# Graph attention on one core: packing moved next to the denominators, signs ahead of the packed copy, a later turn, and a prior in the copies of the sums

## The edit

In a granule TensorE did: negative sums, packing of three granules ahead, positive sums, the turn of what it had packed, denominators. Now it does: negative sums, the turn of what it packed one granule earlier, positive sums, packing, denominators. In a step ScalarE did: copy of the packed numbers, a sign, copy of the bits, a sign. Now it does: a sign, copy of the packed numbers, a sign, copy of the bits. The sums of a half block were copied by VectorE (negative) and ScalarE (positive and denominators) in the following step; now ScalarE copies all three at the end of the step in which they are done, adding a constant to each: a tiny prior (2^-60) with the mean of Wh, so that a row without an edge comes out as the mean by itself. The test for such rows, the product with the mean and its addition are gone from VectorE, as are their links. The end of the second half block moves into the comparisons of the second supertile, after the seventh of thirteen. In the last granule the positive sums are cut in two around the transposes of the denominators.

```diff
@@ -39,6 +39,7 @@
     VTOP = 32000.0
     DTOP = 16384.0
     OFF = -1.0e38
+    PRIOR = 2.0 ** -60
...
@@ -181,11 +183,12 @@
         below_act, below_dve = sem("below_act"), sem("below_dve")
         neg_ready, pos_ready = sem("neg_ready"), sem("pos_ready")
         granule_done = sem("granule_done")
-        acc_act, acc_dve = sem("acc_act"), sem("acc_dve")
+        acc_copied = sem("acc_copied")
         round_pe, round_read = sem("round_pe"), sem("round_read")
         last_den, last_neg, last_pos = sem("last_den"), sem("last_neg"), sem("last_pos")
         last_end, last_stored = sem("last_end"), sem("last_stored")
         end_c, dve_end = sem("end_c"), sem("dve_end")
+        prior_ready = sem("prior_ready")
         num_ready, elu_act, elu_out = sem("num_ready"), sem("elu_act"), sem("elu_out")
         res_in, res_done, stored = sem("res_in"), sem("res_done"), sem("stored")
         rows_pe, first_rows = sem("rows_pe"), sem("first_rows")
...
@@ -333,6 +336,10 @@
 
             make(nc.gpsimd.tensor_scalar(merge[:, :], ident[:, F:P], 1 / LO, 0.0, ALU.mult, ALU.add))
             nc.gpsimd.tensor_tensor(merge[:, :], merge[:, :], ident[:, 0:F], ALU.add).then_inc(merge_ready, 1)
+            make(nc.gpsimd.tensor_tensor(prior_d[:, :], ident[:, 0:1], ident[:, F:F + 1], ALU.add))
+            nc.gpsimd.tensor_scalar(prior_d[:, :], prior_d[:, :], PRIOR * DTOP, 0.0, ALU.mult, ALU.add)\
+                .then_inc(prior_ready, 1)
+
             for g in range(XG // 2, XG):
                 tiles = bass.ts(g, XT)
...
@@ -464,15 +471,26 @@
                         nc.scalar.activation(below_s[:, below0(c) + t, :], s_rows[:, n], ACT.Sign,
                                              bias=sd[:, 1, j:j + 1]).then_inc(below_act, 1)
 
+
+
+                def copy_acc(k, h, part):
+                    nc.scalar.activation(acc_sb[:, k, h * HB + part.start:h * HB + part.stop],
+                                         acc[k][h][:, part], ACT.Identity, bias=prior_n[:, 0:1])\
+                        .then_inc(acc_copied, 1)
+
+                def copy_den(h):
+                    nc.scalar.activation(den_sb[:, bass.ts(h, HB)], den[h][:, :], ACT.Identity,
+                                         bias=prior_d[:, 0:1]).then_inc(acc_copied, 1)
+
                 def copy_sums(b, h):
                     act.wait_ge(granule_done, b * GR + (GR - 1 + h))
-                    nc.scalar.activation(acc_sb[:, 0, bass.ts(h, HB)], acc[0][h][:, :], ACT.Copy)\
-                        .then_inc(acc_act, 1)
-                    nc.scalar.activation(den_sb[:, bass.ts(h, HB)], den[h][:, :], ACT.Copy)\
-                        .then_inc(acc_act, 1)
+                    act.wait_ge(prior_ready, 2)
+                    copy_acc(1, h, slice(0, HB))
+                    copy_acc(0, h, slice(0, HB))
+                    copy_den(h)
 
                 def exp_end(b):
-                    act.wait_ge(num_ready, b + 1)
+                    act.wait_ge(num_ready, b * 2 + 2)
                     nc.scalar.activation(elu, num, ACT.Relu, scale=-1.0).then_inc(elu_act, 1)
                     act.wait_ge(elu_act, b + 1)
                     nc.scalar.activation(elu, elu, ACT.Exp, scale=-1.0).then_inc(elu_out, 1)
...
@@ -486,10 +504,6 @@
                         compare(b, c + 1, n, places)
                     elif not last:
                         compare(b + 1, 0, 1 - n, places)
-                    if i == 0 and not first:
-                        copy_sums(b - 1, 1)
-                    if i == GR - 1:
-                        copy_sums(b, 0)
                     if i == 3 and not first:
                         exp_end(b - 1)
                     if first and h == 0 and c + 1 < XG:
@@ -498,14 +512,16 @@
                     signing = b * GR + (i + LEAD + 1)
                     pc, pq = (i + LEAD) // 2, (i + LEAD) % 2
                     sgc, sgq = (i + LEAD + 1) // 2, (i + LEAD + 1) % 2
-                    if within(packing):
-                        copy_pack(packing, pq)
                     if within(signing):
                         sign(b, sgc, 2 * sgq)
                     if within(packing):
-                        copy_bits(packing, pc % 2, pq)
+                        copy_pack(packing, pq)
+                    if i >= GR - 2 and not (last and i == GR - 1):
+                        copy_sums(b, i - (GR - 2))
                     if within(signing):
                         sign(b, sgc, 2 * sgq + 1)
+                    if within(packing):
+                        copy_bits(packing, pc % 2, pq)
 
                 sign(0, 0, 3)
                 halves_hi(0)
...
@@ -521,18 +537,17 @@
                 for b in range(NB):
                     for i in range(GR):
                         step(b, b % 2, i, first=(b == 0), last=(b == NB - 1))
-                last = NB - 1
+                act.wait_ge(last_neg, 1)
+                copy_acc(1, 1, slice(0, HB))
                 act.wait_ge(last_den, 1)
-                nc.scalar.activation(den_sb[:, bass.ts(1, HB)], den[1][:, :], ACT.Copy).then_inc(acc_act, 1)
+                copy_den(1)
                 for h in range(2):
                     if h == 1:
                         act.wait_ge(last_pos, 1)
                         for u in range(2):
-                            part = bass.ts(u, HB // 2)
-                            nc.scalar.activation(acc_sb[:, 0, bass.ts(2 + u, HB // 2)], acc[0][1][:, part], ACT.Copy)\
-                                .then_inc(acc_act, 1)
+                            copy_acc(0, 1, slice(u * HB // 2, (u + 1) * HB // 2))
                     tiles = bass.ts(h, HT)
-                    act.wait_ge(num_ready, NB + h)
+                    act.wait_ge(num_ready, (NB - 1) * 2 + h + 1)
                     nc.scalar.activation(elu[:, tiles, :], num[:, tiles, :], ACT.Relu, scale=-1.0)\
                         .then_inc(elu_act, 1)
                     act.wait_ge(elu_act, NB + h)
...
@@ -673,7 +688,7 @@
                         nc.vector.scalar_tensor_tensor(feats[:, k, tiles, F:P], feats[:, k, tiles, 0:F], -LO,
                                                        fscaled[k], ALU.mult, ALU.add).then_inc(fts, 1)
 
-                def compare(b, c, n, sums_of=None):
+                def compare(b, c, n, ended=None):
 
                     rows_are_in(v, b, n)
                     wait(v, pos_ready, (b * GR + 2 * c) * 4)
@@ -681,8 +696,8 @@
                         j = tile_of(c, t)
                         ins = nc.vector.tensor_scalar(below8[:, below0(c) + t, :], s_rows[:, n],
                                                       neg_d[:, j:j + 1], 120.0, ALU.is_le, ALU.mult)
-                        if t == by_dve(c)[7] and sums_of is not None:
-                            copy_sums(sums_of, 0)
+                        if t == by_dve(c)[6] and ended is not None:
+                            end_half(ended, 1)
                     ins.then_inc(below_dve, 1)
 
                 def unpack(b, c):
...
@@ -717,11 +732,7 @@
                                                        ALU.bitwise_and, ALU.bitwise_xor)\
                             .then_inc(pos_ready, 1)
 
-                LINKS = 15
-
-                def copy_sums(b, h):
-                    v.wait_ge(granule_done, b * GR + (GR - 1 + h))
-                    nc.vector.tensor_copy(acc_sb[:, 1, bass.ts(h, HB)], acc[1][h][:, :]).then_inc(acc_dve, 1)
+                LINKS = 8
 
                 def den_weighed(h, tiles):
...
@@ -737,37 +748,26 @@
                 def end_half(b, h):
                     def tie(ins, k):
                         ins.then_inc(end_c, 1)
-                        v.wait_ge(end_c, b * LINKS + h * 7 + k)
+                        v.wait_ge(end_c, b * LINKS + h * 4 + k)
 
                     tiles = bass.ds(b * RT + h * HT, HT)
                     v.wait_ge(round_pe, b * 2 + h + 1)
                     tie(den_weighed(h, tiles), 1)
                     tie(den_total(), 2)
-                    tie(nc.vector.tensor_scalar(no_edge[:, h, :], den_row[:, :], 0.0, None, ALU.is_equal), 3)
-                    tie(nc.vector.tensor_tensor(den_row[:, :], den_row[:, :], no_edge[:, h, :], ALU.add), 4)
-                    tie(nc.vector.reciprocal(recip[:, :], den_row[:, :]), 5)
+                    tie(nc.vector.reciprocal(recip[:, :], den_row[:, :]), 3)
                     tie(nc.vector.tensor_tensor(factors[:, :, :], row_f[:, tiles, :],
                                                 recip[:, :].unsqueeze(2).to_broadcast([P, HT, 2]),
-                                                ALU.mult), 6)
+                                                ALU.mult), 4)
                     nc.vector.tensor_tensor(ends, acc[0][h][:, :].rearrange("p (t k f) -> p t k f", t=HT, k=2),
                                             factors[:, :, :].unsqueeze(3).to_broadcast([P, HT, 2, F]),
                                             ALU.mult).then_inc(round_read, 1)
                     v.wait_ge(round_read, b * 2 + h + 1)
```

(133 more changed lines are left out.)

## What the kernel has to compute

```
h = relu(layernorm(x))                       # x: 8192 x 64, fp32
Wh = h @ W                                   # W: 64 x 64
e = leaky_relu((Wh @ a_src)[:, None] + (Wh @ a_dst)[None, :], 0.2)
scores = where(adj > 0, e, -9e15)            # adj: 8192 x 8192, int32 (268 MB)
out = x + elu(softmax(scores, axis=1) @ Wh)
```

## Where the time went without the edit

| what | value |
|---|---|
| median of three runs | 767.48 us |
| the profiled execution: its own time, its span | 766.86 us, 765.2 us |
| TensorE busy | 717.8 us (94%) |
| VectorE busy | 726.9 us (95%) |
| ScalarE busy | 679.0 us (89%) |
| DMA engines, 200 to 660 us | share 1.00 to 1.01, 402 to 406 GB/s |
| signs (ScalarE, 128 x 4096), 128 of them | 3,709 ns each |
| sums (TensorE), 2,048 matmuls | 467.2 us |
| denominators, 2,048 matmuls | 122.3 us |
| packing, 1,024 matmuls | 68.3 us |
| copy of packed numbers (ScalarE, with a bias), of sums (plain) | 684 ns, 606 ns |
| ScalarE idle for packing, 150 to 700 us | 25.7 us in 18 waits |

### Profiler output for the unedited kernel

How to read it: one execution, slowest core, us unless ns; L and a number is a source line. 1 busy time by engine, 2 the same in 40 slices (tenths; PEclk the granted TensorE clock), 3 DMA queues, 4 the chain that set the end, 5 groups by cost and what they waited for, 6 DMA issues and landing times. The chain is left out here.

```text
span 765.2 us, 14501 instructions
## 1 busy us (share of the span) xinstructions
PE 717.8 (94%) x5828; PEld 329.1 (43%) x5828; DVE 726.9 (95%) x1282; ACT 679.0 (89%) x437; POOL 41.9 (5%) x52
## 2 busy tenths in 40 slices
PE   2667998899999999999999999999999999999996
PEld 2532433354444444454444444454444444454444
DVE  4899999899999999999999999999999999999994
ACT  2999999698999899998999899998999899998802
POOL 2200000000000001000030003000000003000100
PEclk9997999999999999999999999999999999999998
DMA  9989999899999999999999999999999999999100
GB/s 241 421 344 391 387 383 379 343 376 349 394 407 421 417 372 403 420 421 383 391 410 420 418 382 404 408 421 388 392 408 421 414 392 394 406 421 396 41 14 16
DMA packets 46868, 279.46 MB, mean 365 GB/s; under 512 B 12048, under 2 KB 12176, under 8 KB 14032
## 3 DMA queue, kind: packets, MB, share of 16 engines
q1 hardware_dynamic: 44448, 270.84, 88.9%
q0 software_dynamic: 2208, 7.60, 2.7%
q10 hardware_dynamic: 144, 0.07, 0.0%
HBM read 276.33 MB, written 2.16 MB: 364 GB/s over the span
## 5 line engine op out<-in xcount | busy, mean ns | idle before, releaser
L398 ACT ACTIVATE signs<-ring,sc 128x4096 fp8e4<-128x4096 int32 x128 | 474.7, 3709 | 0.0
L1008 PE MATMUL bank<-masks,feat 128*128 128x512 fp8e4 x2048 | 467.2, 382 | 3.3 <-issue 2.0
L1008 PEld LDWEIGHTS bank<-masks,feat 128*128 128x128 f16 x2048 | 191.4, 98 | 272.0 <-issue 61.8
L682 DVE TENSOR_SCALAR below<-rows,neg_d 128x1024 uint8<-128x1024 f32 x416 | 280.3, 750 | 4.3 <-DMA rows<-sd_rows 1.0
L709 DVE SCALAR_TENSOR_TENSOR masks<-nibbles,below 128x512 int32<-128x512 int32 x256 | 159.5, 685 | 3.6 <-ACT below L464 2.6
L715 DVE SCALAR_TENSOR_TENSOR masks<-nibbles,masks 128x512 int32<-128x512 int32 x256 | 159.3, 683 | 0.0
L1019 PE MATMUL bank<-masks,den_w 128*2 128x512 fp8e4 x2048 | 122.3, 381 | 0.0
L464 ACT ACTIVATE below<-rows,sd 128x1024 int8<-128x1024 f32 x96 | 106.6, 1148 | 7.2 <-DMA rows<-sd_rows 7.2
L933 PE MATMUL bank<-signs,weigh 128*32 128x512 fp8e4 x1024 | 68.3, 383 | 10.6 <-ACT signs L398 7.8
L405 ACT ACTIVATE packs<-bank,sc 128x512 uint16<-128x512 f32 x64 | 43.8, 684 | 28.3 <-PE bank L933 28.0
L1019 PEld LDWEIGHTS bank<-masks,den_w 128*2 128x2 f16 x2048 | 42.8, 83 | 55.2 <-issue 4.0
(11 more groups left out here) (136 smaller groups left out, 243.6 us busy)
## 6 DMA issues: line engine op xcount, KB each, us to landing
ring<-in_adj SPq DMA_DIRECT2D x128, 2048.0 KB, 12.1
rows<-sd_rows POOLq DMA_DIRECT2D x7, 512.0 KB, 10.9
feat<-in_x SPq DMA_DIRECT2D x4, 512.0 KB, 5.5
big<-in_x POOLq DMA_DIRECT2D x8, 256.0 KB, 10.3
out_x<-big POOLq DMA_DIRECT2D x7, 256.0 KB, 7.3
out_x<-big SPq DMA_DIRECT2D x2, 128.0 KB, 2.1
sd_rows<-sdT ACTq DMA_DIRECT2D x1, 64.0 KB, 7.2
w<-in_L_gnn_W SPq DMA_DIRECT2D x2, 16.0 KB, 3.0
```

Of the source, the lines that this page charges most:

```text
L398: nc.scalar.activation(signs_p[:, s % 2], slots[:, s], ACT.Sign, bias=minus_half, saturate=False).then_inc(signed, 1)
L682: ins = nc.vector.tensor_scalar(below8[:, below0(c) + t, :], s_rows[:, n], neg_d[:, j:j + 1], 120.0, ALU.is_le, ALU.mult)
L1008: ins = nc.tensor.matmul(acc[k][h][:, :], feats[:, k, tile_of(c, t), :], masks8[:, h, k, t, :], start=(c == 0 and t == 0), stop=(c == NC - ...
```

## Forecast, written ahead of the run

TensorE was taken as the bound: 0.15 to 0.2 us saved per granule, 1.2 to 1.6 us per block, 8 to 11 us over seven blocks, block 0 adding little. Forecast 757 us, between 749 and 765.

## Timing with the edit

The edit hardly moved the run time (+0.3%).

The changed kernel takes 769.55 us (median of 18 runs, 767.98 to 771.55); the kernel before, in the same comparison, 767.19 us (18 runs, 765.5 to 768.78). The ratio is 1.003, with a 95% interval of 1.0021 to 1.0039: slower by 0.3%, where 757 us was forecast.

What follows compares the result with a forecast made beforehand.

Steps and rivals of the forecast that it cites:

- TensorE is full before, and sets the pace: TensorE in the kernel before: instructions without a gap for a whole granule, 10.15 us; a block every 85.9 us.
- The saving of a granule, 0.15 to 0.2 us: TensorE's granule: with packing next to the denominators it leaves full-array matmuls once instead of twice, saving 0.15 to 0.2 us.
- the first, 0.10 us: TensorE's granule: the sums ahead of packing take 0.10 us longer than those ahead of turning, counted as saved.
- The change back: TensorE's granule: packing takes 0.06 us above the 0.92 us expected at the denominators' rate, counted as saved.
- hides the wait for packing: ScalarE's step: signing before copying was to hide its wait for packing; no size was given.
- the work per block: Each block: TensorE 84.4 us, ScalarE 84.0 after about 1.7 more for copies, VectorE some 3.5 less of its 85.
- The strongest rival, ScalarE as the bound by its work: Each block: ScalarE keeps idling 3.6 us beside 84.0 of work, so 87.6 us, about 779 us; slower overall given 0.10.
- VectorE gets lighter and stops being a rival for the bound: VectorE per block: loses two copies, the empty-row test and the mean's part, some 3.5 us of 85.
- The last granule changes little: The tail: it changes little, since the last sums still end last; no size was given.

## Review

### Why the prediction was wrong

**The main cause.** The new order saves TensorE about 0.2 us in every granule, but packing now comes 3.7 us later in it, and with only two sign buffers the signs wait for that packing. The copy of the bits now stands behind both signs, and the masks behind the bits. The saved time comes back as TensorE's wait for masks, 12.4 us between 150 and 700 us. With a third sign buffer and nothing else altered the changed kernel took 754.45 us instead of 769.55. The same buffer changed nothing when TensorE and ScalarE kept their old order and all else was as in the changed kernel: 766.47 us, with two buffers 765.43, and the intervals of the two ratios to the kernel before, 0.9976 to 1.0005 and 0.9965 to 0.9987, overlap.

**How it runs, in one supertile.** Timeline of the changed kernel, start us, us, engine, line, and in brackets the idle time before:

```profile
445.23 1.05 PE L916 MATMUL bank<-signs,weigh 128*32 128x512 fp8e4 x16
...
445.97 3.71 ACT L405 ACTIVATE signs<-ring,sc 128x4096 fp8e4<-128x4096 int32 x1 [0.32 <-issue]
...
449.59 0.67 ACT L412 ACTIVATE packs<-bank,sc 128x512 uint16<-128x512 f32 x1
450.16 3.70 ACT L405 ACTIVATE signs<-ring,sc 128x4096 fp8e4<-128x4096 int32 x1
...
453.76 0.58 ACT L418 ACTIVATE bits<-bank 128x512 uint16<-128x512 uint16 x1
454.23 1.14 ACT L471 ACTIVATE below<-rows,sd 128x1024 int8<-128x1024 f32 x1
454.37 0.76 DVE L710 TENSOR_SCALAR nibbles<-bits 128x512 int32<-128x512 int32 x2 [0.47 <-ACT bits L418]
...
455.17 1.05 PE L916 MATMUL bank<-signs,weigh 128*32 128x512 fp8e4 x16
...
455.57 2.50 DVE L724 SCALAR_TENSOR_TENSOR masks<-nibbles,below 128x512 int32<-128x512 int32 x4 [0.44 <-ACT below L471]
...
458.22 3.61 PE L991 MATMUL bank<-masks,feat 128*128 128x512 fp8e4 x16 [0.28 <-DVE masks L724]
...
465.44 1.05 PE L916 MATMUL bank<-signs,weigh 128*32 128x512 fp8e4 x16
```

The first sign starts 0.74 us after packing starts. That is no accident of this place: ScalarE stood idle before a sign 27 times between 150 and 700 us, and 26 of these signs start 0.74 or 0.75 us after a packing starts, though the profile can only call the idle time "issue". What they wait for is in the code: a sign may overwrite its buffer only when the first half of the packing ahead of it has read what the buffer held. From there the chain has almost no slack: sign, copy, sign, bits and a share of the comparisons (`below`) on ScalarE, the nibbles on VectorE as soon as the bits are there, the masks as soon as that comparison is there, then the sums of the next supertile at 458.22, and packing again at 465.44. Two granules take 465.44 - 445.23 = 20.21 us around this ring, although TensorE itself would need 2 x 9.94 = 19.88 (455.17 - 445.23 = 9.94 is a granule without a wait). Where the wait for masks was longer, so was the way round: packing started at 434.46 and 455.17 us, 20.71 apart, with a wait of 0.77 us at 438.01 between them.

**Where the lead went.** In the kernel before (timeline of the same stretch), the bits came long before they were needed:

```profile
445.46 3.71 ACT L398 ACTIVATE signs<-ring,sc 128x4096 fp8e4<-128x4096 int32 x1
...
449.06 0.59 ACT L411 ACTIVATE bits<-bank 128x512 uint16<-128x512 uint16 x1
...
455.46 0.75 DVE L695 TENSOR_SCALAR nibbles<-bits 128x512 int32<-128x512 int32 x2
...
460.44 3.63 PE L1008 MATMUL bank<-masks,feat 128*128 128x512 fp8e4 x16
```

There the bits of a granule that TensorE began at 440.14 us were there at 449.65, after 9.5 us, and VectorE took them 5.8 us later, without idle time. In the changed kernel the granule began at 438.01 and the bits were there at 454.34, after 16.3 us, and VectorE was already waiting. Between the bits and the first sums of the supertile that needs them 10.8 us lay before and 3.9 us now, and nibbles and masks alone fill 3.2 of those. Packing moved from 3.56 us into the granule (443.70) to 7.22 us into it (445.23), and the copy of the bits went behind the second sign. With so little left, VectorE probably cannot smooth its supertiles of unequal length either; no run tests that. In the waits of the changed kernel from 150 to 700 us that is:

```profile
DVE nibbles L710 <- ACT bits L418: 20.2, 13, 3.9
...
ACT signs L405 <- issue: 15.4, 27, 1.0
PE bank L991 <- DVE masks L724: 12.4, 19, 0.9
DVE masks L724 <- ACT below L471: 6.9, 17, 0.4
```

12.4 us over 550 / 86.1 = 6.4 blocks is 1.9 us per block, nearly all of TensorE's idle time. With three sign buffers the same ring reads (timeline):

```profile
438.37 3.69 ACT L405 ACTIVATE signs<-ring,sc 128x4096 fp8e4<-128x4096 int32 x1
...
439.14 1.05 PE L916 MATMUL bank<-signs,weigh 128*32 128x512 fp8e4 x16
...
451.78 3.63 PE L991 MATMUL bank<-masks,feat 128*128 128x512 fp8e4 x16
...
455.25 0.39 PE L926 MATMUL bank<-ident,packs 128*128 128x128 f16 x4
...
455.47 3.62 PE L991 MATMUL bank<-masks,feat 128*128 128x512 fp8e4 x16
...
459.02 1.05 PE L916 MATMUL bank<-signs,weigh 128*32 128x512 fp8e4 x16
...
459.89 1.90 PE L1002 MATMUL bank<-masks,den_w 128*2 128x512 fp8e4 x32
...
461.72 3.63 PE L991 MATMUL bank<-masks,feat 128*128 128x512 fp8e4 x16
```

The sign starts 0.77 us before packing does, and packing comes round in 459.02 - 439.14 = 19.88 us. The Trainium skill ("Perfetto Trace Analysis", Optimization Strategy) says of the same small gap coming back again and again on the engine that should be full that too few buffers can be behind it; this case agrees, with 19 waits of at most 0.9 us that one more buffer removed.

Point by point:

- **TensorE is full before, and sets the pace: right.** A granule took 10.15 us without a gap, and a block 85.9 us.
- **The saving of a granule, 0.15 to 0.2 us: right, it was 0.21 us (10.15 to 9.94).** One change out of full-array matmuls and one back into them are gone, as forecast. The forecast read the first, 0.10 us, from the sums ahead of packing, but those keep it: they take 3.55 us (455.47 to 459.02, before 3.56). It is the turn that got shorter, 0.32 to 0.22 us, now that sums follow and not denominators. The change back was put at 0.06 us and was 0.11: packing takes 0.87 us, before 0.98, now that denominators follow and not sums. The Trainium skill ("TensorEngine Tiling (Array Packing)", Key Properties) states that changing the tiling mode drains TensorE; the 0.1 us at each of these places agrees with such a cost. Over eight granules and seven blocks 0.21 us is 11.8 us, and it was there to be had: with three sign buffers a block took 84.0 us.
- **ScalarE's order "hides the wait for packing": this is the step that failed.** The forecast compared the work per block of TensorE, ScalarE and VectorE, 84.4, 84.0 and 81.5 us, and took the largest as the period; TensorE's wait for masks stood in it at nothing. The work was forecast well, 84.2, 83.9 and 81.8 us measured, but the period was 86.1. The forecast did not follow when each buffer comes free. The sign was put ahead of the packed copy, but it has to wait for half of that packing all the same, because there are two buffers; and packing itself had moved 3.7 us later into the granule. TensorE waited for masks 1.9 us per block, about what the new order saves it, and a third sign buffer ended that wait.
- **The strongest rival, ScalarE as the bound by its work, was wrong too.** It would have given 779 us. With the copies of the negative sums back on VectorE the kernel took 769.05 us, and ScalarE just waited longer before its signs. With three sign buffers the same ScalarE work fits in blocks of 84.0 us.
- **VectorE gets lighter and stops being a rival for the bound: right, and by itself that is worth little.** With the copies, the prior and the lighter end but the old order the kernel took 765.43 us, 0.24% less than before, though VectorE had lost 24.5 us of 726.9.
- **The last granule changes little: right.** VectorE's last instruction starts at 762.27 us, before at 762.18, although ten instructions of its end part are gone or on ScalarE.

What stays open: where the 0.3% comes from, by which the changed kernel is slower and not just as fast. The wait for masks gives back what the new order saves; up to VectorE's last instruction the two traces differ by 0.1 us. With the old order kept and the rest of the change made, the ratio was 0.9976, and with all of the change 1.003, so the new order costs about 0.5% on top of the rest. But those two kernels also differ in where the copies of the sums stand, and the new order with the copies as before, in the next step, took 796.54 us; in its trace TensorE waited 20.2 us for those copies. Whether moving the copy of the bits alone would have sufficed was not tried.

### What to carry to other kernels

When a change moves work to a later place in a loop over several engines, the engines' busy times cannot tell what it does: follow one item around the ring, from the release of its buffer to the next release, and compare that with the period. A later reader of a buffer wants one more buffer in the same edit; here 4 KB per partition made 754.45 us of 769.55. And an idle time that always ends at the same distance from the same event, here 0.74 to 0.75 us, points to a semaphore, even where the profile calls it "issue". If taking work off that engine only lengthens the idle time, the engine's work is not the bound.

### What was not expected of the hardware

A change between full-array matmuls and those on column strips costs about 0.1 us at each of the three places where the traces let it be compared, and it shows in the group ahead of the change (the fourth place, the denominators ahead of sums, is the same in both orders): 16 sums took 3.55 to 3.56 us ahead of packing and 3.46 to 3.47 ahead of the turn, the turn 0.32 us ahead of the denominators and 0.22 ahead of sums, packing 0.98 us ahead of sums and 0.87 ahead of the denominators. A granule had four such changes and now has two, and became 0.21 us shorter.

A DMA share of 1.00 was no sign of a limit: at 1.00 to 1.01 the engines moved 402 GB/s in the changed kernel and 414 GB/s with the third sign buffer, in the same stretch from 480 to 570 us.
